# Blocks of z and out laid end to end, and rows of x and y in neighbouring pairs: one layer of a graph network

## What was changed

Three layouts change, and with them the transfers. `zT` and `out` hold their four quarters one after the other in each partition, where a quarter's rows had lain 4 KB apart; the scratch holds each quarter as 128 stretches of 8 KB, one for each partition, where it had lain in rows of 2 KB. In the tail, a piece of x or y held rows p and p + 128 of 256 in partition p, two stretches of 4 KB in memory; it now holds rows 2p and 2p + 1, one stretch of 8 KB. To match that, the transposes take every second column of the out piece: tile t takes those of parity t % 2 in half t // 2 of the piece. The relu of the last graph's first unit works by halves of columns as before. All other instructions are the same in number, shape and order.

```diff
@@ -50,11 +50,12 @@
     x_rows = x.rearrange("b (c p) (i h) -> b c p i h", p=P, i=2)
     x_blocks = x.rearrange("b (p j c) (i h) -> b i j p c h", p=P, j=2, i=2)
     w_blocks = expert_w.rearrange("e (j t p) (i k) -> e i j p t k", j=2, p=P, i=2)
-    outT = nc.dram_tensor("outT_scratch", (B, K, N), F32, kind="Internal").ap()
-    outT_blocks = outT.rearrange("b (i c p) (j n) -> b i j p c n", i=2, p=P, j=2)
+
+    outT_blocks = nc.dram_tensor("outT_scratch", (B, 2, 2, P, HC * HALF), F32, kind="Internal").ap()
     TILES = HALF // P
-    x_pairs = x.rearrange("b (j t p) h -> (b j) p t h", t=2, p=P)
-    y_pairs = y.rearrange("b (j t p) h -> (b j) p t h", t=2, p=P)
+
+    x_pairs = x.rearrange("b (j p t) h -> (b j) p (t h)", t=2, p=P)
+    y_pairs = y.rearrange("b (j p t) h -> (b j) p (t h)", t=2, p=P)
 
     with ExitStack() as whole:
         def sem(name):
@@ -74,8 +75,8 @@
 
         adjT = place("adjT", [P, C, N], ADJ)
         L = [place(f"l{n}", [P, HC, HALF], LSRC + n * 8 * KB) for n in range(4)]
-        zT = place("zT", [P, C, N], ZT)
-        out = place("out", [P, C, N], OUT)
+        zT = place("zT", [P, 4, HC, HALF], ZT)
+        out = place("out", [P, 4, HC, HALF], OUT)
         s_hi = [place(f"s_hi{q}", [P, 2, HALF], SR + q * 8 * KB, F32R) for q in range(4)]
         s_lo = [place(f"s_lo{q}", [P, 2, HALF], SR + q * 8 * KB + 4 * KB, F32R) for q in range(4)]
         s_sum = [place(f"s_sum{q}", [P, 2, HALF], SR + q * 8 * KB + 4 * KB) for q in range(4)]
@@ -88,8 +89,13 @@
 
         def quarter(tile, i, j, u=None):
 
-            chunks = slice(i * HC, (i + 1) * HC) if u is None else slice(i * HC + 2 * u, i * HC + 2 * u + 2)
-            return tile[:, chunks, j * HALF:(j + 1) * HALF]
+            first, last = (0, HC) if u is None else (2 * u, 2 * u + 2)
+            if tile is adjT:
+                return tile[:, i * HC + first:i * HC + last, j * HALF:(j + 1) * HALF]
+            return tile[:, 2 * i + j, first:last, :]
+
+        def whole_block(tile, i, j):
+            return quarter(tile, i, j).rearrange("p c n -> p (c n)")
 
         def part(tile, u):
             return tile[:, 2 * u:2 * u + 2, :]
@@ -114,7 +120,7 @@
         ident = sb("ident", [P, P])
 
         sums = sb("sums", [P, B, C, 3])
-        junk = sb("junk", [P, N], BF16)
+        junk = sb("junk", [P, 2, HALF], BF16)
         scale, shift = sb("scale", [P, B, C]), sb("shift", [P, B, C])
         choice = sb("choice", [1, B])
         choice_all = sb("choice_all", [P, B])
@@ -170,7 +176,7 @@
 
         xs = quarter(out, 0, 1)
         first_lanes = [xs[:, 0:2, :], xs[:, 2:4, :], quarter(out, 0, 0, 0), quarter(out, 0, 0, 1)]
-        r_w_rows = out[:, HC, 0:QUADRANT * E]
+        r_w_rows = quarter(out, 1, 0)[:, 0, 0:QUADRANT * E]
 
 
         const_ready = sem("const_ready")
@@ -300,10 +306,10 @@
                                  table.rearrange("e (c p) -> (e c) p", p=P)).then_inc(gb_in, 16)
 
                 def load_out(graph, j, s, i):
-                    sp.dma_start(out_pieces[s][i], outT_blocks[graph, i, j]).then_inc(out_in[s], 16)
+                    sp.dma_start(out_pieces[s][i].rearrange("p c n -> p (c n)"), outT_blocks[graph, i, j]).then_inc(out_in[s], 16)
 
                 def load_rows(pair, s, h):
-                    sp.dma_start(x_pieces[s][h][:], x_pairs[pair]).then_inc(x_in[s][h], 16)
+                    sp.dma_start(x_pieces[s][h][:].rearrange("p t h -> p (t h)"), x_pairs[pair]).then_inc(x_in[s][h], 16)
 
                 sp.wait_ge(lo_ready, splits_after(last, 6, 1))
                 for j in range(2):
@@ -481,8 +487,9 @@
                                 pe.wait_ge(relu_done, t // 2 + 1)
                             if not by_rows and t == 0 and c % HC == 0:
                                 pe.wait_ge(relu_done, n * 2 + (c // HC + 1))
-                            last = pe.transpose(tile_ps[t][:, c * P:(c + 1) * P],
-                                                out_pieces[s][c // HC][:, c % HC, t * P:(t + 1) * P], ident[:])
+                            by_tile = out_pieces[s][c // HC].rearrange("p c (h n t) -> p c h t n", h=2, t=2)
+                            last = pe.transpose(tile_ps[t][:, c * P:(c + 1) * P], by_tile[:, c % HC, t // 2, t % 2, :],
+                                                ident[:])
                         last.then_inc(tile_turned, 1)
 
                 for n in range(2):
@@ -564,7 +571,7 @@
                     if run and s == 6:
                         act.sem_inc(carried, 1)
                         for c in range(HC):
-                            last = act.activation(out[:, c, HALF:N], acc[(run + s) % 2][:, c, :], ACT.Copy,
+                            last = act.activation(quarter(out, 0, 1)[:, c, :], acc[(run + s) % 2][:, c, :], ACT.Copy,
                                                   accum_out=sums_of(b, c, 1))
                             if isinstance(b, int) and c < HC - 1:
                                 last.then_inc(last_copied, 1)
@@ -577,19 +584,21 @@
                     act.wait_ge(squared, b * C + (n + 1))
                     act.sem_inc(carried, 1)
                     c = (n + HC) % C
-                    act.activation(junk[:], out[:, c, :], ACT.Square, accum_out=sums_of(b, c, 2)).then_inc(squared, 1)
+                    i, row = divmod(c, HC)
+                    act.activation(junk[:], out[:, 2 * i:2 * i + 2, row, :], ACT.Square,
+                                   accum_out=sums_of(b, c, 2)).then_inc(squared, 1)
 
                 def square_last(n, i, j):
 
                     for c in range(HC):
                         act.wait_ge(squared, (B - 1) * C + (n * HC + c + 1))
-                        act.activation(junk[:, 0:HALF], out[:, i * HC + c, j * HALF:(j + 1) * HALF], ACT.Square,
+                        act.activation(junk[:, 0, :], quarter(out, i, j)[:, c, :], ACT.Square,
                                        accum_out=last_sums[:, 1, i * HC + c, j:j + 1]).then_inc(squared, 1)
 
                 def store(b, half):
                     for j2 in range(2):
                         n = 2 * half + j2
-                        act.dma_start(outT_blocks[b, half, j2], quarter(out, half, j2)).then_inc(out_stored[n], 16)
+                        act.dma_start(outT_blocks[b, half, j2], whole_block(out, half, j2)).then_inc(out_stored[n], 16)
 
                 def step(b, j):
 
@@ -668,7 +677,7 @@
                                               scale=ln_scale[s][:, 2 * h + t:2 * h + t + 1])
                     last.then_inc(y_ready, 1)
                     act.wait_ge(y_ready, n * 2 + (h + 1))
-                    act.dma_start(y_pairs[pair], x_pieces[s][h][:]).then_inc(y_stored[s][h], 16)
+                    act.dma_start(y_pairs[pair], x_pieces[s][h][:].rearrange("p t h -> p (t h)")).then_inc(y_stored[s][h], 16)
 
                 act.wait_ge(bn_ready, 1)
                 for h in range(2):
@@ -769,7 +778,7 @@
                 def add_and_sum(b, first, half, other):
 
                     for c in range(HC):
-                        dest = out[:, first + c, half * HALF:(half + 1) * HALF]
+                        dest = quarter(out, first // HC, half)[:, c, :]
                         last = dve.scalar_tensor_tensor(out=dest, in0=dest, scalar=1.0, in1=other(c), op0=ALU.mult,
                                                         op1=ALU.add, accum_out=sums_of(b, first + c, half))
                     last.then_inc(dve_evac, 1)
@@ -789,7 +798,7 @@
                     tile = out if run else zT
                     dve.wait_ge(act_evac, act_evac_after(b, run, 4))
                     if run:
-                        add_and_sum(b, HC, 1, lambda c: out[:, c, HALF:N])
+                        add_and_sum(b, HC, 1, lambda c: quarter(out, 0, 1)[:, c, :])
                     else:
                         dve.tensor_tensor(quarter(tile, 1, 1), quarter(tile, 1, 1), quarter(tile, 0, 1),
                                           ALU.add).then_inc(dve_evac, 1)
@@ -932,7 +941,7 @@
                             dve.wait_ge(last_copied, c + 1)
                         else:
                             dve.wait_ge(act_evac, act_evac_after(B - 1, 1, 5))
-                        half_row = out[:, c, HALF:N]
+                        half_row = quarter(out, 0, 1)[:, c, :]
                         last = dve.scalar_tensor_tensor(out=last_junk[c][:], in0=half_row, scalar=1.0, in1=half_row,
                                                         op0=ALU.mult, op1=ALU.mult, accum_out=last_sums[:, 1, c, 1:2])
                     then(last)
```

## The computation

```python
scores = x.mean(axis=1) @ router_w + router_b
top1 = jnp.argmax(scores, axis=-1)
W = expert_w[top1]
support = jnp.einsum('bnh,bhk->bnk', x, W)
out = jnp.einsum('bnm,bmk->bnk', adj, support)
# per expert: mean and var of out over all rows of its graphs
y = (out - m) * inv * bn_gamma[top1][:, None, :] + bn_beta[top1][:, None, :]
x = _layernorm(x + jax.nn.relu(y), axis=-1)
```

## Where the time went without the edit

| what | value |
|---|---|
| median of three runs | 2929.17 us (2929.05 to 2929.22) |
| the profiled execution's own time | 2928.95 us |
| its span | 2927.2 us |
| busy: TensorE, VectorE, ScalarE | 2639.8, 2517.5, 1668.2 us |
| the tail, read from the timeline | from about 2452 us to the end |
| transfers from 2480 us to the end | 174.84 MB, mean 390 GB/s |
| loads of x in the tail | 64, 1024 KB each, median 20.4 us from issue to landing |
| stores of y | 64, 1024 KB each, median 9.0 us from issue to landing |
| stores of out | 60, 1024 KB each, median 5.4 us from issue to landing |

### Its profile

One profiled execution on the slowest core, in us unless ns is written; L12 is line 12 of the kernel. 1 busy time (PEld: TensorE's weight loads), 2 busy tenths in 40 slices (PEclk: granted clock), 3 DMA queues, 4 the chain that ended last, 5 costly groups with the idle time before them and its releaser, 6 DMA issues.

```text
span 2927.2 us, 37111 instructions
## 1 busy us (share of the span) xinstructions
PE 2639.8 (90%) x11843; PEld 2203.1 (75%) x11843; DVE 2517.5 (86%) x2808; ACT 1668.2 (57%) x1829; POOL 227.3 (8%) x282
## 2 busy tenths in 40 slices
PE   8999999999999999999999999999999997444443
PEld 7888888888888888888888888888888886333443
DVE  8988989898989898989898989898898985777776
ACT  4554555555555546554646464546455555777775
POOL 1101010101010000000000000010101001111111
PEclk9999999999999999999999999999999998666676
DMA  6645454555545454545454545454545437999997
GB/s 195 158 154 126 143 122 151 118 168 115 172 111 167 112 154 127 159 122 146 134 131 148 129 136 133 148 117 154 126 139 126 139 121 269 384 414 413 413 414 318
DMA packets 268749, 528.97 MB, mean 181 GB/s; under 512 B 15986, under 2 KB 77618, under 8 KB 268722
## 3 DMA queue, kind: packets, MB, share of 16 engines
q1 hardware_dynamic: 186402, 328.87, 34.9%
q0 software_dynamic: 32384, 67.12, 12.8%
q10 hardware_dynamic: 49936, 132.65, 11.7%
HBM read 398.56 MB, written 130.02 MB: 181 GB/s over the span
## 4 chain that ended last, share of the span: by engine, by line
PE 83%; SPq 9%; DVE 3%; ACT 2%; DMA 2%; issue 1%; POOL 0%; ACTq 0%; DVEq 0%; POOLq 0%
PE acc L411 82%; SPq L306 6%; SPq L303 3%; ACT x_piece L667 1%; DMA out<-outT_scratch 1%; DVE x_piece L1007 1%; DVE ln_stats L1010 1%; DMA l<-in_x 1%; ACT out L646 0%; ACT zT L646 0%; PE acc L484 0%; DMA out_y<-x_piece 0%; DVE l L723 0%; POOL ln_mean_etc L388 0%; DVE s_lo L760 0%
## 5 line engine op out<-in xcount | busy, mean ns | idle before, releaser
L411 PE MATMUL acc<-t_hi,s_hi 128*128 128x512 f32 x3584 | 1394.8, 389 | 0.6 <-DVE t_lo L763 0.6
L411 PE MATMUL acc<-t_hi,s_lo 128*128 128x512 f32 x3584 | 1394.2, 389 | 0.0
L411 PE MATMUL acc<-t_lo,s_hi 128*128 128x512 f32 x3584 | 1394.2, 389 | 0.0
L411 PEld LDWEIGHTS acc<-t_hi,s_hi 128*128 128x128 f32 x3584 | 672.7, 188 | 141.2 <-DVE t_lo L763 1.1
L411 PEld LDWEIGHTS acc<-t_hi,s_lo 128*128 128x128 f32 x3584 | 672.7, 188 | 139.9
L411 PEld LDWEIGHTS acc<-t_lo,s_hi 128*128 128x128 f32 x3584 | 672.7, 188 | 139.4
L760 DVE TENSOR_TENSOR s_lo<-l,s_hi 128x1024 fp32r<-128x1024 f32 x384 | 467.4, 1217 | 242.3 <-ACT s_hi L530 241.0
L530 ACT ACTIVATE s_hi<-l 128x1024 fp32r<-128x1024 f32 x384 | 404.5, 1053 | 334.2 <-PE acc L411 325.7
L549 ACT ACTIVATE t_hi<-zT 128x1024 fp32r<-128x1024 f32 x192 | 201.4, 1049 | 121.2 <-DVE zT L723 121.2
L707 DVE STREAM_TRANSPOSE adjT<-adj_raw 128x1024 f32<-128x1024 f32 x120 | 258.3, 2153 | 0.0
L549 ACT ACTIVATE t_hi<-adjT 128x1024 fp32r<-128x1024 f32 x192 | 201.8, 1051 | 86.3 <-DVE adjT L723 86.3
(11 more groups left out here) (109 smaller groups left out, 1895.1 us busy)
## 6 DMA issues: line engine op xcount, KB each, us to landing
out<-in_x POOLq DMA_DIRECT2D x128, 512.0 KB, 5.6
l<-in_L_gnn_expert_w SPq DMA_DIRECT2D x64, 1024.0 KB, 5.1
x_piece<-in_x SPq DMA_DIRECT2D x64, 1024.0 KB, 20.4
out_y<-x_piece ACTq DMA_DIRECT2D x64, 1024.0 KB, 9.0
l<-in_x SPq DMA_DIRECT2D x63, 1024.0 KB, 6.1
adj_raw<-in_adj SPq DMA_DIRECT2D x480, 128.0 KB, 4.1
outT_scratch<-out ACTq DMA_DIRECT2D x60, 1024.0 KB, 5.4
zT<-outT_scratch SPq DMA_DIRECT2D x20, 1024.0 KB, 18.1
```

The costliest lines, as they stand in the source:

```text
L411: last = pe.matmul(acc[bank_set][:, i, :], st[q][:, t, rows], mv[q][:, t, :], start=(first and t == 0 and n == 0), stop=(close and t == 1 ...
```

## Timing with the edit

The edit hardly moved the run time (-0.16%).

| | before | after |
|---|---|---|
| median | 2929.30 us (20 runs) | 2924.69 us (20 runs) |
| the profiled execution's own time | 2928.95 us | 2924.99 us |
| its span | 2927.2 us | 2923.3 us |

The ratio after to before is 0.9984, with a 95% interval of 0.9977 to 0.9991: 4.6 us or 0.16% faster, more than the measurement is uncertain by and less than 0.2% of the time.

The account below looks back on a forecast made before the run. The prediction took the tail's loop from engine to engine, 13.93 us a unit, to set the pace. From 2929.2 us it took 3.0 us for late loads and 3 us for crowded queues: 2923.3 us, 2917 to 2930 in 8 of 10 cases.

Parts of the forecast that it names:

- the lateness: Tail, last three units: late loads cost 44.76 us where undisturbed units take 41.79; 3.0 us of gain counted.
- the crowding: Tail, ScalarE idle before the relu, 0.81 against 0.46 us: fewer pieces ease queues, up to 9 us; 3 us counted.
- stay ahead of the loop to the end: Tail: if a unit's transfers drop below about 14.9 us, the loads' lead lasts; 3.0 us go, the loop gets no shorter.
- transposes that read every second column: Tail transposes, stationary side at a stride of two values: nothing counted; stride of eight took 199 ns against 188.
- The strongest way to the other side: Tail: strided loads or larger transfers holding back loop waits lengthen units by 0.3 us, 9 us over 31; 2935 us.

## Review

### Why the prediction came out near: the lateness was sized too small, the crowding was not there

The main cause of the measured outcome: the tail is paced by the loop relu, transposes, addition, statistics, scale, normalisation, and not by its transfers, although all DMA engines are busy. In the kernel before, the transfers were late only for the last three of its 32 units (a unit is 512 rows of the result, an undisturbed one has no late load). The layouts of 8 KB took that lateness away, 3.5 us, and shortened the issue of each store of y by 0.04 us, 1.1 us over 29 units. That makes 4.6 us, 0.16%.

The last four units took 58.48 us before and 54.81 us after the change, and 54.94 us with the blocks of z and out alone, which leaves the store's issue as it was: 3.54 us for the late loads, 0.13 us for the issue. The 25 units ahead of them took 349.40 us before and 348.48 us after, 0.92 us for the issue.

- The forecast said that the transfers, once a unit's 6.29 MB take less than some 14.9 us, stay ahead of the loop to the end. Right: they went from 413 to 427 GB/s, from 15.2 to 14.7 us a unit, and no wait for a load of out was left. With the blocks of z and out alone (2 KB stretches made 8 KB) the rate was 423 GB/s, 14.9 us a unit, no load was late and the kernel was 3.3 us faster; with the rows of x and y in pairs alone (4 KB made 8 KB) it was 416 GB/s, 15.1 us a unit, two loads were still late, which cost 0.9 us, and the kernel was 3.7 us faster. With the layouts of before and half of x left out of the loads, it was 3.9 us faster. Three ways to the same few microseconds: there is nothing more behind the loads.
- The Trainium skill, "DMA: Bandwidth & Descriptors", section "Specifications", gives 512 bytes as the least transfer for line rate. By that 2, 4 and 8 KB would move alike; here they don't quite, 3% lie between 413 and 427 GB/s, and the measurement decides. The same page of the Trainium skill, section "Where 436 GB/s comes from", puts the ceiling of the ports through which the DMA engines reach SBUF at 435.2 GB/s; the 427 GB/s measured lie 2% below it.
- The forecast took 3.0 us for the lateness. That term was too small, 3.5 us were measured: an undisturbed unit was taken as 13.93 us, from a stretch that lies almost wholly in the loop, but the last units run in the part of the program that is written out behind the loop, where a unit takes 13.73 us. The excess was counted from the wrong level.
- The forecast counted 3 us for gaps ahead of the relu, 0.81 us in the middle of the tail and 0.46 us late, because fewer pieces would ease crowded queues. This step failed. After the change the gaps were 0.77 and 0.42 us: only the 0.04 us went, with the issue of the store, 0.38 us before and 0.34 us after. The gap fell late because the loop had ended there, not because the loads had. With half of x left out of the loads it stayed at 0.80 us, though loads of out then landed 11 to 12 us after their issue for 20 to 22 us before. With ScalarE's loop written out it was 0.42 us all through, at the same 427 GB/s, and the changed kernel took 2918.6 us instead of 2924.7 us. Even so only 0.24 of the 0.35 us reached a unit (13.95 us in the loop, 13.71 us written out), as the wait for GpSimd's scale grew in exchange, from 2.0 to 2.3 us; the forecast let the gap pass in full.

The trace of the kernel before held a hint, ScalarE's register operations at the relu and at the issue of the store of y (count, ns min/median/max, first and last start in us):

```profile
L646 ACTq FUSED_REGOPS  x128: 55/55/80, 2501.8 to 2831.9; - x128
...
L671 ACTq DMA_DIRECT2D out_y<-x_piece x64: 378/383/449, 2480.3 to 2922.7; - x64
L671 ACTq FUSED_REGOPS  x48: 46/52/52, 2509.3 to 2836.9; - x48
L671 ACTq MOVE out_y<-x_piece x48: 29/29/29, 2509.4 to 2836.9; - x48
```

48 of 64 issues have register operations. They run from 2501.8 to 2836.9 us, and the longer gaps from 2502.0 to 2837.7 us. By counts and medians they add up to some 11 us (an estimate), of the 13.4 us that the gaps lost when the loop was written out. How much of the gap is these operations and how much the loop's waits and its branch was not tried.

- The forecast counted nothing for transposes that read every second column. Right for the time, though the loads of the stationary side got longer. Its reason was weak: it compared a stride of eight, 199 ns, with the 188 ns of the products, but the transposes of the tail took 196 to 201 ns before the change without any stride. Weight loads after the change, by line (busy us, mean ns):

```profile
L417 PEld LDWEIGHTS acc<-t_hi,s_hi 128*128 128x128 f32 x3584 | 672.8, 188 | 139.8 <-issue 0.2
...
L491 PEld LDWEIGHTS acc<-ident,out 128*128 128x128 f32 x384 | 68.5, 218 | 101.8 <-ACT out L655 88.3 <-issue 12.6 <-DVE x_piece L1016 0.7
```

The same transposes before:

```profile
L484 PEld LDWEIGHTS acc<-ident,out 128*128 128x128 f32 x384 | 65.3, 196 | 109.0 <-ACT out L646 95.9 <-issue 12.5 <-DVE x_piece L1007 0.7
```

A mean load went from 196 to 218 ns; it was 220 ns with the pairs of rows alone and 198 ns with the blocks alone. The loop doesn't show it: an undisturbed unit took 13.70 us with the stride and 13.73 us without, and that difference is the store's issue.

- The strongest way to the other side, longer units by held back waits of the loop, did not come: no kernel had longer units than before.
- The granted clock of TensorE, of which the forecast said nothing, doesn't explain the gain. From 2500 to 2900 us it was 0.69 before and 0.70 after the change, 0.68 with the blocks alone (units of 13.98 us, as before) and 0.65, the lowest, with the loop written out, where the units were shortest.

The time named was 2923.3 us (its own terms add up to 2923.2 us), 1.4 us below the measured one. The forecast took off 6.0 us, the measurement 4.6 us: 0.5 us too little for the lateness, nothing for the 1.1 us of the shorter issue, and 3.0 us for crowding that was not there. That it came so near is in part luck: of the 9 us that crowding could have been worth a third was counted, without a measurement behind it, and the issue that was left out made up for part of that. The outcome, within 0.2%, had been given 0.43, and over 0.2% faster 0.45.

### What to carry to other kernels

Busy DMA engines don't say that transfers set the pace (with half of x left out their share still read 1.02, at 374 GB/s): where the loads have a lead, only the units for which a load comes late are worth anything, and a wait that replaces another wait has to be taken off. Measure the undisturbed step in the same piece of program as the disturbed one, since a loop and the iterations written out beside it run at different speeds. A short gap on an engine that stands in a loop of dependences counts in every iteration, less what another wait gives back; look for register operations ahead of the next instruction before blaming the memory system.

### What the runs showed of the hardware

- ScalarE's loop over 24 units of the tail cost 0.24 us a unit (13.95 us against 13.71 us with the loop written out), and the kernel took 6.1 us more with it; writing the loop out was worth more than the whole change of layout.
- Where that loop turned, once in six units, the gap ahead of the relu was 1.2 us for the 0.8 us elsewhere, but the wait for GpSimd's scale was 0.4 us shorter there and the unit no longer.
- The issue of a 1 MB transfer whose partitions are one stretch took 0.34 us, and 0.38 us with two stretches of 4 KB, on ScalarE. Which of it is the shape of the access and which the number of pieces was not tried.
- GpSimd's issues of the summing loads of x took 878 ns in the mean after the change and 1086 ns before, with 18432 packets for 32384 on its queue, as their target is now one stretch in each partition (880 ns with the blocks of z and out alone, 1086 ns with the pairs of rows alone). They lie off the path; the main stretch got no shorter.
